# Cross-attention of the second decoder layer: scores, weighted values, then both transposes of a slot

### What does this kernel compute?

```python
def _L1_xattn_ref(x, latents, ln1_w, ln1_b, ln2_w, ln2_b, Wq, Wkv, Wo):
    xn = _layernorm(x, ln1_w, ln1_b)
    latn = _layernorm(latents, ln2_w, ln2_b)
    q = latn @ Wq
    kv_input = jnp.concatenate([xn, latn], axis=1)
    k, v = jnp.split(kv_input @ Wkv, 2, axis=-1)
    q, k, v = (heads(q), heads(k), heads(v))
    scale = 1.0 / np.sqrt(np.sqrt(DIM_HEAD))
    weight = jnp.einsum('bhld,bhnd->bhln', q * scale, k * scale)
    weight = jax.nn.softmax(weight.astype(jnp.float32), axis=-1)
    out = jnp.einsum('bhln,bhnd->bhld', weight, v)
    return out.transpose(0, 2, 1, 3).reshape(b, l, INNER) @ Wo

x = x + _L1_xattn_ref(ctx_1024, _layernorm(x, axis=-1), ...)
```

### What was edited?

On TensorE a slot now begins with the scores, then the weighted values; both pairs of transposes come behind them, with the projections between and after. On VectorE a slot now begins with the reciprocals and the maxima; the copy of the weighted values follows the slot of its product (lag 3 for lag 4), and the copies of the transposes come behind.

```diff
                 def slot(t, s, u):
                     mine = groups[u] if has(t, 1) else ()
                     two, three = earlier(t, s, u, 2), earlier(t, s, u, 3)
+                    if has(t, 0):
+                        scores(t, s, u)
+                    if live(three):
+                        weigh(*three)
                     if live(two):
                         turn(two[0], two[2], 0)
                     for i in mine[:1]:
                         project(t + 1, 1 - s, i)
-                    if has(t, 0):
-                        scores(t, s, u)
                     if live(two):
                         turn(two[0], two[2], 1)
-                    for i in mine[1:2]:
-                        project(t + 1, 1 - s, i)
-                    if live(three):
-                        weigh(*three)
-                    for i in mine[2:]:
+                    for i in mine[1:]:
                         project(t + 1, 1 - s, i)
                     if u == 3 and has(t, -1):
                         output(t - 1, 1 - s)
...
                 def slot(t, s, u):
                     mine = groups[u] if has(t, 1) else ()
-                    one, two, four = (earlier(t, s, u, lag) for lag in (1, 2, 4))
-                    if live(four):
-                        o_copy(*four)
+                    one, two, three = (earlier(t, s, u, lag) for lag in (1, 2, 3))
+                    if live(one):
+                        invert(one[0], one[2])
+                    if has(t, 0):
+                        maxima(t, u)
+                    if live(three):
+                        o_copy(*three)
                     if live(two):
                         copy_turned(two[0], two[2], 0)
-                    if live(one):
-                        invert(one[0], one[2])
                     for i in mine[:1]:
                         v_copy(t + 1, 1 - s, i)
-                    if has(t, 0):
-                        maxima(t, u)
                     if live(two):
                         copy_turned(two[0], two[2], 1)
                     for i in mine[1:]:
```

### What did one profiled run look like?

The page is one execution under the profiler, slowest core; times in us unless marked ns, Lnnn a source line. Parts: engine busy times, 40 slices in busy tenths (PEclk is TensorE's granted clock), DMA queues, the critical chain, the costliest instruction groups (busy, mean ns, idle before and its releaser), DMA issues. The chain is left out here.

```text
span 3072.5 us, 74420 instructions
## 1 busy us (share of the span) xinstructions
PE 2578.0 (84%) x25425; PEld 2088.7 (68%) x25429; DVE 1726.8 (56%) x4329; ACT 1272.6 (41%) x3959; POOL 1022.8 (33%) x1320
## 2 busy tenths in 40 slices
PE   4998796376999999999764789989995996997796
PEld 3776785055677777777654667776884885776685
DVE  2555486654566666666566546664443894554434
ACT  2443343344444444444333345552452662443253
POOL 2000542035222232232324234444543452001654
PEclk8999897578999999999877989998997998997798
DMA  1000000003000000000200000011331000001333
GB/s 50 2 0 1 12 1 8 0 4 107 1 0 0 0 0 0 0 0 0 57 1 5 14 9 1 1 47 56 103 88 37 1 0 3 2 0 42 101 109 87
DMA packets 108175, 73.20 MB, mean 24 GB/s; under 512 B 19087, under 2 KB 101232, under 8 KB 107731
## 3 DMA queue, kind: packets, MB, share of 16 engines
q1 hardware_dynamic: 99795, 53.96, 6.2%
q0 software_dynamic: 8192, 16.79, 1.8%
HBM read 42.15 MB, written 28.57 MB: 23 GB/s over the span
## 5 line engine op out<-in xcount | busy, mean ns | idle before, releaser
L1520 POOL TENSOR_TENSOR l_xattn_probs<-l_xattn_probs,l_xattn_rsum 128x820 f32<-128x820 f32 x128 | 198.7, 1553 | 509.6 <-DVE l_xattn_rsum L1727 509.6
L1682 ACT ACTIVATE l_xattn_probs<-l_xattn_scores,l_xattn_neg_max 128x205 f32<-128x205 f32 x512 | 214.6, 431 | 169.5 <-DVE l_xattn_neg_max L1720 169.5
L1735 DVE COPY l_xattn_probs_t<-l_xattn_pt 103x512 f32<-103x512 f32 x256 | 175.4, 685 | 64.4 <-PE l_xattn_pt L1606 64.4
L2712 DVE TENSOR_TENSOR l_ffn_hidden<-l_ffn_silu,l_ffn_up 128x256 f32<-128x256 f32 x184 | 77.5, 421 | 184.4 <-ACT l_ffn_silu L2540 181.3
L1606 PE MATMUL l_xattn_pt<-ident,l_xattn_probs 128*103 128x128 f32 x1024 | 167.0, 286 | 4.5 <-DVE l_xattn_probs_t L1735 2.9
L1606 PEld LDWEIGHTS l_xattn_pt<-ident,l_xattn_probs 128*103 128x103 f32 x1024 | 127.0, 168 | 43.7 <-issue 43.4
L2540 ACT ACTIVATE l_ffn_silu<-l_ffn_gate 128x256 f32<-128x256 f32 x184 | 70.7, 384 | 195.5 <-PE l_ffn_up L2451 195.5
L2352 POOL DMA_INDIRECT mix_in<-l_ffn_tokens,l_ffn_row_of x128 | 123.2, 962 | 85.3 <-DVE l_ffn_row_of L2619 47.8
L1720 DVE TENSOR_REDUCE l_xattn_neg_max<-l_xattn_scores 128x4 f32<-128x820 f32 x128 | 129.3, 1010 | 38.7 <-PE l_xattn_scores L1592 38.4
L1623 PEld LDWEIGHTS l_xattn_o<-l_xattn_probs_t,l_xattn_v 103*64 103x64 f32 x2048 | 109.2, 136 | 60.3 <-issue 55.9
L1623 PE MATMUL l_xattn_o<-l_xattn_probs_t,l_xattn_v 103*64 103x128 f32 x2048 | 140.1, 279 | 0.7 <-DVE l_xattn_heads_out_t L1743 0.7
(11 more groups left out here) (746 smaller groups left out, 7185.1 us busy)
## 6 DMA issues: line engine op xcount, KB each, us to landing
mix_out<-l_ffn_sorted SPq DMA_DIRECT2D x20, 512.0 KB, 3.3
l_ffn_sorted<-mix_in SPq DMA_DIRECT2D x12, 512.0 KB, 5.5
mix_in<-zeros SPq DMA_DIRECT2D x10, 512.0 KB, 5.3
l_ffn_sorted<-mix_in SPq DMA_DIRECT2D x8, 448.0 KB, 6.8
mix_in<-l_ffn_tokens,l_ffn_row_of POOLq DMA_INDIRECT x128, 2.2
l_ffn_sorted<-mix_in SPq DMA_DIRECT2D x8, 256.0 KB, 2.9
mix_out<-l_ffn_sorted SPq DMA_DIRECT2D x8, 192.0 KB, 2.0
out<-x_tokens SPq DMA_DIRECT2D x2, 640.0 KB, 4.4
```

The source lines that it names most:

```text
L1520: nc.gpsimd.tensor_tensor(P[:, u, :, 0:NK], P[:, u, :, 0:NK], rsum[:, u, :].unsqueeze(2).to_broadcast([128, 4, NK]), ALU.mult) \
L1682: last = nc.scalar.activation(P[:, u, hh, 0:NK], S_ps[:, u % 2, eo, jj * NK:(jj + 1) * NK], ACT.Exp, bias=nmax[:, u % 2, eo, jj:jj + 1], a ...
L1735: nc.vector.tensor_copy(PT[:, u % 2, pair, :], PT_ps[0:KH, :]).then_inc(turned_copied.sem, 1)
```

### What were the times without the change?

| what | value |
| --- | --- |
| time, median of 3 | 3072.87 us (3072.71 to 3074.12) |
| the profiled execution: time, span | 3074.3 us, 3072.5 us |
| values weighted for the first time, for the last | at 794.4 us, 1492.6 us |
| PE / DVE / ACT / POOL busy, whole span | 84% / 56% / 41% / 33% |
| DVE busy, 1000 to 1200 us | 125.47 us of 200 |
| one exponential of a head (ACT): activation, reading its sum | 431 ns, 205 ns |
| copy of q, of k out of PSUM (ACT) | 597 ns, 514 ns |
| copy of half a group's transposes (DVE, L1735) | 685 ns |
| copy of a group's weighted values (DVE, L1743) | 424 ns |
| maxima of a group (DVE, L1720) | 1010 ns |

### Faster or slower?

New time over old: 1.029, so slower.

The changed kernel takes 3162.41 us (median, 3161.46 to 3170.08) against 3073.49 us for the kernel before in the same comparison: a ratio of 1.029, with a 95% interval of 1.027 to 1.0311. It is 89 us slower. The profiled execution has a span of 3160.7 us.

What follows compares the result with a forecast made beforehand. The prediction took TensorE to bound the kernel in this stage: a row gains 3.2 us of stalls and loses 0.4 in saved switches, so 2.8 us, over 32 rows 90 us. It forecast 3163 us, range 3112 to 3195.

Steps and rivals of the forecast that it cites:

- TensorE bounds the stage: In the changed stage TensorE is busy 200.00 of 200 us at full clock, about 22.2 us a batch row.
- In the second slot: Second slot of a row: VectorE's first transposes copy waits behind late exponentials, stalling TensorE's second pair some 1.5 us.
- The third slot repeats it: Third slot of a row: exponentials wait for the second k part, held back by the earlier stall; again about 1.5 us.
- The other two slots stall little: The row's other two slots: no copies of q and k stand ahead, so they stall 0.2 us together.
- One switch between half-array and full-array products saved in each slot: TensorE, each slot: one switch fewer between half-array and full-array products, 0.1 us saved each, 0.4 us a row.
- The sum: Per row, 3.2 us of stalls added and 0.4 saved: 2.8 us, over 32 rows 90 us.
- The other side: Queues run far enough ahead that the bank is free in time; 128 saved switches of 0.1 us: 3060 us; faster 0.08.

### Why was the prediction right, and which steps were mis-sized?

The main cause of the loss is that the second pair of transposes waits for the one PSUM bank it shares with the first, and that the changed order leaves TensorE only one projection to do meanwhile, since the scores that used to stand between the pairs moved to the head of the slot. TensorE's idle time before the transposes rose from 4.5 to 86.9 us, and the kernel by 89 us. With one more projection moved between the pairs, and nothing else changed, the kernel took 3076.08 us, a ratio of 1.0002 to the kernel before. How long the bank is held has two parts. About 50 of the 89 us come from VectorE being held up by late exponentials: with ScalarE's exponentials put ahead of its copies of q and k the changed kernel took 3111.8 us in place of 3162.41. The other 38 us come mostly from the round trip itself (transposes, VectorE's copy, next transposes), at least 1.70 us from pair to pair even where VectorE stood ready.

Point by point; a row is the work on one batch row, in four slots:

- **TensorE bounds the stage, so a stall there is paid in full.** Right. It was busy 200 of 200 us and then 178.95 of 200. A row took 22.43 us (the prediction has 22.2, outside its sum), and now 25.27 in the row read (from 999.84 us) and 25.17 on average: 2.7 to 2.8 more, as the 2.8 forecast. Over 31 rows the average gives 85 us.
- **In the second slot the copy of the transposes falls behind reciprocal, maxima and weighted values, with the exponentials ending about 2.3 us into the slot.** Right. The slot's scores start at 1004.80 and the reciprocal at 1007.12, 2.32 us later. The copy starts at 1008.59 and the second pair at 1009.42. Without a stall transposes and one k projection take 1.21 us (0.52, and 0.69 for a k projection with another behind it), and the pairs are 2.70 us apart: a stall of 1.49 us against the 1.5 forecast. The Trainium skill says in "PSUM — Partial Sum Buffer", section "Engine vs sequencer instructions", that ScalarE, VectorE and GpSimd work through their queues strictly in order. The trace agrees: the transposes had started at 1006.72 and ended by the model at 1007.40, and their copy began only 1.19 us after that, behind three others (0.18 us after in the fourth slot, where VectorE stood ready).
- **The third slot repeats it at 1.5 us, as its exponentials wait for a k part that the stall held back.** Right in kind: ScalarE stood idle for 2.16 us before it copied that k part at 1010.91. The size was 0.3 us too large: 2.62 us between the pairs against 1.38 of work (0.52 and half of the 1.72 that two v projections take side by side) is 1.24 us.
- **The other two slots stall little, 0.2 us together.** This term was mis-sized. The pairs are 1.75 and 1.70 us apart where TensorE has 1.41 and 1.38 us of work, 0.66 us together. The prediction looked for stalls only where exponentials are late and did not price the round trip through the bank. For the same reason it gave all of the two long stalls to VectorE's order, while 0.3 to 0.5 us of each would have come anyway.
- **One switch between half-array and full-array products saved in each slot, 0.4 us a row.** Right in kind and mis-sized too: the traces give about 0.7 us. In the changed kernel a k projection takes 0.79 us to the next start when the scores follow and 0.69 when another k projection does (1.48 for two with scores behind them). A pair of transposes takes 0.52 behind a half-array product and, in the kernel before, 0.44 behind a projection. One such change less in each of four slots is 4 times 0.18 us. The Trainium skill says in "TensorEngine Tiling (Array Packing)", section "Key Properties", that a change of the tiling mode drains TensorE. The 0.10 and 0.08 us above fit that, though no trace here shows the draining itself.
- **The sum.** It came out in part by luck, as its errors cancel: the long stalls 0.3 us less than forecast, the short ones 0.5 more, the saving 0.3 more, and the second pairs, which had to wait, 0.05 us slower each (0.49 for 0.44).
- **The other side, that the queues run ahead and only the saved switches count.** It did not happen; it would have needed work between the pairs. With two projections there the idle time before the transposes is 11.4 us, and a row takes 22.32 us on average, 0.1 less than before: the saving is real, but most of it goes into waits that stay. Of this the total of 3076.08 us shows nothing, since the rows also begin earlier by 4 us and end at the same time.

### What carries over to other kernels?

Where two groups of work share one PSUM bank through another engine's copy, write down the round trip from the start of the first to the start of the second at its shortest (1.70 us here, with four transposes and a copy of 0.69 us), and then again with the copying engine held up by whatever stands ahead in its program. Put at least that much independent work between the two on the bounding engine: the scores did this here by standing where they stood. An order on TensorE and an order on the copying engine are one decision: TensorE's new order alone made this kernel 2.5% slower and VectorE's alone 12.5% (a single run), and in the kernel with both, one projection moved gave the whole loss back.

### What did the runs show of the hardware?

TensorE's granted clock stayed at 1.00 through idle stretches of 1.0 to 1.3 us, two in each row of the changed kernel. In the kernel with only VectorE's order changed TensorE was idle for 2.24 us before the transposes at 1013.67, and the granted clock of the matmuls behind read 0.50 from 1014.4 to 1016.4 us, the lower of its two levels (1.2 GHz of 2.4), and 1.00 again from 1017.4. Four transposes took 0.70 us to the next start there, against 0.49 behind an equally long idle stretch (2.25 us) at 1004.68, after which the clock stayed at 1.00. So of stalls of the same length some cost more than themselves and some do not. In sum that kernel's clock was 0.90 over the stage and its TensorE busy for 803 us in place of 695, and this is why it came out above its expected range.
